# Adaptive-norm attention block with an expert layer: PSUM and the order of TensorE's work dealt anew

## The chip, the cores and the metric

One core of one Trainium2 chip runs the whole program. The time is the device time of one execution in microseconds (us), as the median of several runs. PE is TensorE, DVE is VectorE, ACT is ScalarE, POOL is GpSimd, and SP is the engine that issues most transfers.

## The reference

Two batches of 1024 tokens, 128 features. A small product of a condition gives shifts, scales and gates. Then come causal attention with 16 heads of 8 features, and a layer that chooses one of 8 experts per token.

```python
h = _layernorm(x, axis=-1) * (1 + ca) + sa
q, k, v = (einsum('bsi,io->bso', h, W).reshape(B, S, 16, 8).swapaxes(1, 2) for W in (Wq, Wk, Wv))
q, k = _apply_rope(q), _apply_rope(k)
scores = jnp.where(causal, einsum('bhqd,bhkd->bhqk', q, k) / 8 ** 0.5, -jnp.inf)
out = einsum('bhqk,bhkd->bhqd', softmax(scores, axis=-1), v)
x = x + ga * einsum('bsi,io->bso', out.swapaxes(1, 2).reshape(B, S, D), Wo)
h = _layernorm(x, axis=-1) * (1 + cb) + sb
idx = argmax(einsum('bsd,td->bst', h, sign(tile_sigs)), axis=-1)
x = x + gb * (einsum('bsd,tde->bste', h, W) + b)[token, idx[token]]
```

## The kernel before

**Start.** Four chunks of 512 tokens are normalised, projected to q, k and v and rotated. q and k are split into three bf16 parts each, so that six products of parts (48 rows, with 8 features) give a score to nearly f32 accuracy. The parts go through DRAM into stacks `qs` and `ks`, with heads on two halves of the partitions (rows from 0 and from 64).

**Groups.** 32 pairs of batch and head make 8 groups of 4 heads. Each group has a pass for the row maxima and a pass for the weighted sums. The maxima of group u+1 are computed during the sums of group u, while those of group 0 come before everything. Groups 1 to 6 run in a loop of two groups a round. Group 7 has no maxima beside it; instead the output projection, second norm and routing of the first chunks are put in. The experts of the four chunks follow.

**Maxima.** `max_items` (L46) lists 36 items for a group. Each fills one 512-column bank of `ring` (two banks, item n in bank n % 2) for two heads on one half of the rows: "diag" adds a causal mask by a matmul with `causal_bf` (L411) under four 128-column matmuls, "wide", "two" and "full" have none. DVE reduces the bank into `pmax` (L878 to L888) and `s_free` gives it back. `row_max` (L896) takes the maximum of the parts, POOL splits it into three bf16 parts, PE transposes them into `misc` (L435), ACT copies them to `mt` (L682), and SP brings them into three more rows of `qs`, so that the score matmul subtracts the maximum itself.

**Sums.** The 12 steps k (`STEPS`, L63) are blocks of 128 keys against 512 queries. A step has two score units (`score_unit`, L437), one per pair of heads: two matmuls of 51 rows on the two halves, into one of two pairs of banks of `st` (four banks). ACT takes the exponential of both banks at once (L693) into one of three buffers `prob`. POOL zeroes what is above the diagonal (L1129). `weighted_sum` (L453) multiplies it with `vg` in four f32 matmuls that stand side by side in `pv` (L465), here called a PV, LAG = 2 steps behind. At the end of each 512 queries ACT copies `pv` to `uo` (L700), PE transposes it into `misc` (L472), and DVE divides (`normalise`, L898).

**What sets the order.** Every engine runs its own instructions in order and waits by semaphores. PE's order is that of `group` (L536): `SHARE` (L68) says how many items stand before, between and after the parts of a step. PE waits for `s_free` before an item, for `p_ready` before a score unit (the exponential two units earlier has read the banks), for `masked` and `p_ready` before a PV, and for `u_ready` before the first PV of new queries.

## Time and profile before

| what | us |
|---|---|
| median of 3 runs | 373.93 (371.21 to 374.12) |
| the profiled execution | 375.4 |
| its span in the profile | 373.7 |
| PE, DVE, ACT, POOL busy in it | 313.0, 275.1, 193.2, 117.5 |

The span is the time between the first and the last instruction of the profiled execution. Busy times of different engines overlap. A matmul's duration includes the time until its last result is in PSUM, so the distance between the starts of two matmuls is shorter than the duration of one.

### The profile page before, as it was taken

Reading aid. Unit: us, or ns where it says so; the run is one execution under the profiler, and the core shown is the slowest. Engines: PE = TensorE matmul, PEld = TensorE weight load, DVE = VectorE, ACT = ScalarE, POOL = GpSimd, SP = SyncE. Lnnn points to the kernel's source line nnn. Section 1 sums busy time; section 2 is a strip of 40 time slices with the busy share of each in tenths; the row PEclk is TensorE's granted clock in tenths of the full one; section 3 lists DMA queues with packets and bytes.
Section 4 is the critical chain, followed back from the end, with each engine's and each line's share of the span. In section 5 each row is a group of like instructions: output and inputs, shape, how many; then the busy total and the mean of one; then the engine's idle time right before and its main releaser. Section 6 shows DMA issues by size and latency. Waiting matters only on the chain.

```text
span 373.7 us, 7308 instructions
## 1 busy us (share of the span) xinstructions
PE 313.0 (84%) x2222; PEld 131.5 (35%) x2238; DVE 275.1 (74%) x597; ACT 193.2 (52%) x311; POOL 117.5 (31%) x210
## 2 busy tenths in 40 slices
PE   2884578898998898899899899899889989969693
PEld 2773421321342243243234234234223334525241
DVE  4688589756788788888788888878886213697966
ACT  1143310055667567567567576666757864535320
POOL 5274546090330330241132032033033033060531
PEclk9996865557999999999999999999999976999899
DMA  7025691000110020011011011011000000000101
GB/s 226 22 93 176 200 322 54 3 0 1 46 46 1 13 73 5 3 49 40 0 43 43 1 42 43 1 42 43 1 0 1 1 2 0 2 1 29 30 0 56
DMA packets 20793, 16.41 MB, mean 44 GB/s; under 512 B 2554, under 2 KB 20644, under 8 KB 20772
## 3 DMA queue, kind: packets, MB, share of 16 engines
q1 hardware_dynamic: 20624, 15.76, 13.7%
q10 hardware_dynamic: 148, 0.39, 0.3%
q8 instruction: 11, 0.18, 0.2%
q14 instruction: 10, 0.08, 0.1%
HBM read 8.61 MB, written 7.34 MB: 43 GB/s over the span
## 4 chain that ended last, share of the span: by engine, by line
PE 62%; DVE 24%; issue 5%; ACT 4%; DMA 2%; POOL 1%; SPq 1%; DVEq 0%; ACTq 0%; POOLq 0%
PE ring L406 20%; PE pv L465 17%; PE st L449 7%; DVE pmax L888 6%; PE ring L411 4%; DVE pmax L885 4%; DVE xh L807 3%; PE st L533 3%; ACT prob L693 3%; DVE pmax L878 2%; PE ring L491 1%; PE misc L472 1%; DVE stats L778 1%; PE ring L506 1%; PE st L363 1%
## 5 line engine op out<-in xcount | busy, mean ns | idle before, releaser
L693 ACT ACTIVATE prob<-st 128x1024 f32<-128x1024 f32 (+1 forms) x192 | 149.2, 813 | 85.4 <-PE st L449 83.9
L406 PE MATMUL ring<-ks,qs 48*128 48x128 bf16 (+2 forms) x640 | 107.2, 281 | 29.0 <-DVE pmax L888 13.4
L888 DVE TENSOR_REDUCE pmax<-ring 128x1 f32<-128x512 f32 x128 | 81.5, 685 | 17.9 <-PE ring L406 17.1
L1129 POOL TENSOR_SCALAR_AFFINE_SELECT prob<-prob 128x512 f32<-128x512 f32 x64 | 40.9, 638 | 156.1 <-ACT prob L693 156.1
L465 PE MATMUL pv<-prob,vg 128*32 128x512 f32 (+3 forms) x768 | 84.7, 515 | 0.0
L406 PEld LDWEIGHTS ring<-ks,qs 48*128 48x128 bf16 x640 | 39.9, 98 | 122.5 <-DVE pmax L888 61.4
L449 PE MATMUL st<-qs,ks 51*128 51x512 bf16 (+3 forms) x384 | 81.0, 342 | 1.3 <-ACT prob L693 1.2
L878 DVE TENSOR_REDUCE pmax<-ring 128x4 f32<-128x512 f32 x64 | 43.7, 690 | 18.6 <-PE ring L406 17.1
L882 DVE TENSOR_REDUCE pmax<-ring 128x2 f32<-128x512 f32 x64 | 41.4, 686 | 5.0 <-PE ring L406 4.7
L449 PEld LDWEIGHTS st<-qs,ks 51*128 51x128 bf16 x384 | 25.4, 95 | 15.9 <-ACT prob L693 8.8
L885 DVE TENSOR_REDUCE pmax<-ring 128x4 f32<-128x512 f32 x32 | 21.2, 687 | 5.7 <-PE ring L406 5.5
L533 PE MATMUL st<-wffn_g,h2t 128*128 128x512 f32 x44 | 23.0, 640 | 0.0
L465 PEld LDWEIGHTS pv<-prob,vg 128*32 128x32 f32 x768 | 15.4, 109 | 19.6 <-issue 15.6
L411 PE MATMUL ring<-causal_bf,ident_bf 128*128 128x512 bf16 x48 | 20.4, 424 | 0.4 <-DVE pmax L885 0.3
L1045 POOL TENSOR_TENSOR rstd<-var_eps,mhalf 128x4 f32<-128x4 f32 x8 | 8.2, 1031 | 31.7 <-DVE var_eps L783 31.7
L1167 POOL TENSOR_TENSOR prob<-prob 128x1024 f32<-128x1024 f32 (+2 forms) x9 | 13.0, 1449 | 10.0 <-ACT prob L726 9.5
L807 DVE TENSOR_SCALAR xh<-x,mv,rstd 128x128 f32<-128x128 f32 x16 | 11.6, 784 | 4.8 <-POOL rstd L1045 4.8
L726 ACT ACTIVATE prob<-st,onehot 128x128 f32<-128x128 f32 x32 | 9.1, 369 | 10.6 <-PE st L533 10.5
L363 PE MATMUL st<-wqkv,ht 128*128 128x256 f32 x32 | 11.5, 522 | 3.6 <-ACT ht L647 3.6
L411 PEld LDWEIGHTS ring<-causal_bf,ident_bf 128*128 128x128 bf16 x64 | 6.3, 98 | 21.4 <-issue 13.9
L682 ACT COPY mt<-misc 48x128 bf16<-48x128 bf16 x16 | 4.1, 255 | 18.6 <-PE misc L435 18.6
L1052 POOL TENSOR_TENSOR roped<-rot_a,rot_b 128x512 f32<-128x512 f32 x8 | 10.0, 1268 | 8.6 <-DVE rot_b L832 8.6
(118 smaller groups left out, 292.8 us busy)
## 6 DMA issues: line engine op xcount, KB each, us to landing
parts_dram<-parts SPq DMA_DIRECT2D x8, 384.0 KB, 3.1
qs<-parts_dram SPq DMA_DIRECT2D x32, 96.0 KB, 2.1
ks<-parts_dram SPq DMA_DIRECT2D x32, 96.0 KB, 2.2
parts_dram<-parts SPq DMA_DIRECT2D x8, 256.0 KB, 3.0
x_sb<-in_L_attn_x SPq DMA_DIRECT2D x4, 256.0 KB, 3.5
parts_dram<-parts SPq DMA_DIRECT2D x8, 128.0 KB, 2.4
out_x<-x SPq DMA_DIRECT2D x4, 256.0 KB, 2.3
wffn<-in_L_ffn_W SPq DMA_DIRECT2D x1, 512.0 KB
```

The costliest lines, as they stand in the source:

```text
L406: return pe.matmul(bank[:, col:col + P * w], q[r:r + SROWS, i // CT, pair, P * (i % CT):P * (i % CT) + P], k[r:r + SROWS, j // CT, pair, P ...
L411: pe.matmul(bank, ident_bf[:], causal_bf[:].rearrange("p m k -> p (m k)"), start=True, stop=False)
L449: last = pe.matmul(st[:, 2 * (unit % 2) + half, off:CHUNK], ks[par][r:r + KROWS, j // CT, pair, P * (j % CT):P * (j % CT) + P], qs[par][r: ...
L465: last = pe.matmul(pv[VW * s:VW * s + VW, off:CHUNK], vg[par][:, j, s, :], prob[k % PRING][:, s, off:CHUNK], start=(j == 0), stop=(j == (7 ...
L533: pe.matmul(y_banks[m % len(y_banks)], h2t[e][:, P * t:P * t + P], wffn_g[:, e // 2, 4 * half:4 * half + 4, :].rearrange("p t e -> p (t e) ...
L693: nc.scalar.activation(prob[k % PRING][:, 2 * pair:2 * pair + 2, off:CHUNK], st[:, b0:b0 + 2, off:CHUNK], ACT.Exp, scale=SCALE).then_inc(p ...
L807: last = nc.vector.tensor_scalar(xh[:, t, :], src[:, t, :], mv[:, t, 0:1], rstd[:, t:t + 1], ALU.subtract, ALU.mult)
L878: last = nc.vector.tensor_reduce(pmax[:, hl, half, :, i:i + 2, 0].rearrange("p s i -> p i s"), bank.rearrange("p (i a k) -> p i a k", i=2, ...
L882: last = nc.vector.tensor_reduce(pmax[:, hl, half, :, i, 1], bank.rearrange("p (a k) -> p a k", a=2), AX_X, ALU.max)
L885: last = nc.vector.tensor_reduce(pmax[:, hl, half, :, i0:i1 + 1:i1 - i0, 2].rearrange("p s i -> p i s"), bank.rearrange("p (i a k) -> p i ...
L888: last = nc.vector.tensor_reduce(to(what[0], what[1], 3), bank, AX_X, ALU.max)
L1129: nc.gpsimd.affine_select(out=d, in_=d, compare_op=ALU.is_ge, fill=0.0, base=0, pattern=[[0, GH], [1, P]], channel_multiplier=-1).then_inc ...
```

## The change

PSUM's eight banks are dealt anew. `ring` has four banks, used as two pairs; `st` has three single banks; `pv` stays; `misc` is gone. Its transposes of maxima now go into the next bank of `st`, and its transposes of sums take a turn in `ring`.

- **Maxima.** 18 units instead of 36 items. A unit fills both banks of a pair, one for each half of the rows, matmul by matmul in turn (`both`), and DVE reads 1024 columns in one instruction.
- **Scores.** 36 fills of 512 columns instead of 24 units of 2x128 to 2x512. A narrow block shares its bank with another: 384 columns of one with 128 of another, or 256 of two heads. Fill n goes to bank n % 3, and waits until exponential n - 3 is done.
- **Exponentials.** 36 of 512 columns, each into one of 12 slots of `prob`. PVs are 10 per group; two of them hold 4 more matmuls of 128 columns.
- **Order.** 18 beats of two fills. `UNITS_AT` says how many units stand ahead of a beat's fills, `PV_AT` and `PV_NEXT` which PV follows them. The transposes of sums stand before unit 6 (those of the group before) and at the end of beat 17. The copy of the lower maxima stands before exponential 7 and that of the next upper ones before 31; the copies of sums stand before 7 and 32.

```diff
+def score_fills():
+    fills, blocks = [], []
+    for c in (1, 0):
+        for j in range(CT * c + 1):
+            blocks.append([(c, j, [(len(fills) + s, 0) for s in range(GH)])])
+            fills += [[(c, j, s, 0)] for s in range(GH)]
+        j = CT * c
+        blocks.append([(c, j + 1, [(len(fills) + s, 0) for s in range(GH)]), (c, j + 3, [(len(fills) + s, 3 * P) for s in range(GH)])])
+        fills += [[(c, j + 1, s, 0), (c, j + 3, s, 3 * P)] for s in range(GH)]
+        blocks.append([(c, j + 2, [(len(fills) + s % 2, 2 * P * (s // 2)) for s in range(GH)])])
+        fills += [[(c, j + 2, h, 0), (c, j + 2, 2 + h, 2 * P)] for h in range(2)]
...
+NFHI, NBHI = 26, 7
+SB = 3
+PB = 12
...
+UNITS_AT = [2] + [1] * 16 + [0]
+PV_AT = {3: 0, 5: 1, 7: 2, 9: 3, 12: 4, 14: 5, 15: 6, 17: 7}
+PV_NEXT = {1: 8, 2: 9}
+LO_MAX_AT, HI_MAX_AT = 7, 31
+LO_COPY_AT, HI_COPY_AT = 7, 32
+LO_SUMS_AT = 6
...
+RING = {"first": [*range(NU), "own"],
+        "mid": [*range(LO_SUMS_AT), "before", *range(LO_SUMS_AT, NU), "own"],
+        "last": ["before", "own", "end"]}
...
-        st = psum("st", [P, 4, CHUNK])
-        ring = psum("ring", [P, 2, CHUNK])
+        st = psum("st", [P, SB, CHUNK])
+        ring = psum("ring", [P, 4, CHUNK])
         pv = psum("pv", [P, CHUNK])
-        misc = psum("misc", [P, CHUNK])
...
-        prob = [sb(f"prob{i}", [P, GH, CHUNK]) for i in range(PRING)]
+        prob = sb("prob", [P, PB, CHUNK])
...
+            def max_unit(u, a, par, n):
+                kind, *what = UNITS[n]
...
+                pe.wait_ge(s_free, ring_count(u, n) + 1)
+                at = ring_bank(u, n)
+                banks = [ring[:, at, :], ring[:, at + 1, :]]
+                def both(col, pair, i, j, w, start=True, stop=True):
+                    for half in range(2):
+                        r = HALF * half
+                        last = pe.matmul(banks[half][:, col:col + P * w], q[r:r + SROWS, i // CT, pair, P * (i % CT):P * (i % CT) + P],
+                                         k[r:r + SROWS, j // CT, pair, P * (j % CT):P * (j % CT + w)], start=start, stop=stop)
+                    return last
...
+            def max_transpose(a, par, hl, bank, *waits):
                 u = 2 * a + par
-                waits = [(mparts_ready, 2 * u + (1 if hl else 2))]
-                if isinstance(u, int) and u < 2 and (hl or u == 0):
-                    if u or not hl:
-                        waits.append((mt_ready, 2 if hl else 1))
-                else:
-                    waits.append((att_ready, 2 * u - (2 if hl else 1)))
-                held_by(pe, const_done, 1, *waits)
-                pe.transpose(misc_bf[0:GH * 3 * CT, :], msp[hl][:].rearrange("p f k s i -> p (f k s i)"), ident_bf[:]).then_inc(mtp_full, 1)
-            def score_unit(a, par, k, pair):
-                c, j = STEPS[k]
+                held_by(pe, const_done, 1, (mparts_ready, 2 * u + (1 if hl else 2)), *waits)
...
+                pe.wait_ge(p_ready, NF * u + n + 1)
+                for c, j, s, col in FILLS[n]:
+                    r, off = HALF * (s % 2), max(0, P * j - CHUNK * c)
+                    last = pe.matmul(st[:, n % SB, col:col + CHUNK - off], ks[par][r:r + KROWS, j // CT, s // 2, P * (j % CT):P * (j % CT) + P],
+                                     qs[par][r:r + KROWS, c, s // 2, off:CHUNK], start=True, stop=True)
...
+            def weighted_sums(a, par, b):
                 u = 2 * a + par
-                off = max(0, P * j - CHUNK * c)
-                if k == 0:
+                if b == 0:
                     pe.wait_ge(vg_ready, u + 1)
-                if j == 0:
-                    pe.wait_ge(u_ready, 2 * u + (1 - c))
-                if P * j >= CHUNK * c:
-                    pe.wait_ge(masked, 8 * u + (k - 4) + 1)
-                pe.wait_ge(p_ready, 2 * NS * u + 2 * k + 2 + 2)
-                for s in range(GH):
-                    last = pe.matmul(pv[VW * s:VW * s + VW, off:CHUNK], vg[par][:, j, s, :], prob[k % PRING][:, s, off:CHUNK],
-                                     start=(j == 0), stop=(j == (7 if c else 3)))
+                if b in (0, NBHI):
+                    pe.wait_ge(u_ready, 2 * u + (1 if b else 0))
+                pe.wait_ge(p_ready, NF * u + LAST_FILL[b] + 1 + SB)
+                if BLOCKS[b][0][1] >= CT * BLOCKS[b][0][0]:
+                    pe.wait_ge(masked, len(MASKS) * u + MASKS_TO[b])
+                for c, j, at in BLOCKS[b]:
+                    off = max(0, P * j - CHUNK * c)
+                    for s, (f, col) in enumerate(at):
+                        last = pe.matmul(pv[VW * s:VW * s + VW, off:CHUNK], vg[par][:, j, s, :], prob[:, f % PB, col:col + CHUNK - off],
+                                         start=(j == 0), stop=(b in (NBHI - 1, NB - 1)))
...
+            def sum_transposes(u, c, at):
+                v, what = at
                 pe.wait_ge(u_ready, 2 * u + (2 - c))
+                pe.wait_ge(s_free, ring_count(v, what) + (2 if stage(v) == "last" else 1))
...
+                for b in range(BEATS):
+                    for _ in range(UNITS_AT[b] if more else 0):
+                        if n == LO_SUMS_AT and not first:
+                            sum_transposes(u - 1, 0, (u, "before"))
+                        max_unit(u, na, npar, n)
                         n += 1
-                for k in range(NS):
-                    items(SHARE[k][0])
-                    score_unit(a, par, k, 0)
-                    items(SHARE[k][1])
-                    if k >= LAG:
-                        weighted_sum(a, par, k - LAG)
-                    elif not first:
-                        weighted_sum(a + par - 1, 1 - par, NS + k - LAG)
-                    items(SHARE[k][2])
-                    score_unit(a, par, k, 1)
-                    items(SHARE[k][3])
-                    if k == 1:
-                        max_transpose(a, par, 0)
-                    if k == 3 and not first:
-                        pe.wait_ge(mt_ready, 2 * u + 2)
-                        sum_transposes(u - 1, 0)
-                    if k == 9 and more:
-                        max_transpose(na, npar, 1)
-                    if k == 11:
-                        pe.wait_ge(*((mt_ready, 2 * u + 3) if more else (att_ready, 2 * u)))
-                        sum_transposes(u, 1)
+                    if b == LO_SUMS_AT and not more:
+                        sum_transposes(u - 1, 0, (u, "before"))
+                    for f in (2 * b, 2 * b + 1):
+                        if f == LO_MAX_AT + 1:
+                            pe.wait_ge(mt_ready, 2 * u + 2)
+                        if f == HI_MAX_AT + 1 and more:
+                            pe.wait_ge(mt_ready, 2 * u + 3)
+                        score_fill(a, par, f)
+                        if f == LO_MAX_AT:
+                            max_transpose(a, par, 0, (f + 1) % SB, (p_ready, NF * u + f + 2))
+                        if f == HI_MAX_AT and more:
+                            max_transpose(na, npar, 1, (f + 1) % SB, (p_ready, NF * u + f + 2))
+                    if b in PV_NEXT and not first:
+                        weighted_sums(a + par - 1, 1 - par, PV_NEXT[b])
+                    if b in PV_AT:
+                        weighted_sums(a, par, PV_AT[b])
+                    if b == BEATS - 1:
+                        sum_transposes(u, 1, (u, "own"))
...
+                before, b = prob_free(n)
+                if not (before and isinstance(u, int) and u == 0):
+                    act.wait_ge(pv_done, NB * (u + before) + b + 1)
+                act.wait_ge(st_full, NF * u + n + 1)
+                nc.scalar.activation(prob[:, n % PB, :], st[:, n % SB, :], ACT.Exp, scale=SCALE).then_inc(p_ready, 1)
...
+                    if n == LO_COPY_AT and not first:
+                        copy_sums(u - 1, 0)
+                    if n == LO_MAX_AT:
+                        copy_max(a, par, 0, (n + 1) % SB)
+                    if n == HI_MAX_AT and more:
+                        copy_max(a + par, 1 - par, 1, (n + 1) % SB)
+                    if n == HI_COPY_AT:
+                        copy_sums(u, 1)
+                    probabilities(a, par, n)
...
+                nc.vector.tensor_reduce(dst, src, AX_X, ALU.max).then_inc(s_free, 1)
```

PE in the middle of group 0 (`ring` maxima, `st` scores, `pv` sums), before, steps 2 and 3:

```order
L465 MATMUL pv<-prob,vg 32x512 x4
L406 MATMUL ring<-ks,qs 128x128 x8
L449 MATMUL st<-qs,ks 128x512 x2
L406 MATMUL ring<-ks,qs 128x512
L449 MATMUL st<-qs,ks 128x512 x2
L406 MATMUL ring<-ks,qs 128x512
L465 MATMUL pv<-prob,vg 32x512 x4
L406 MATMUL ring<-ks,qs 128x512 x2
```

And now, beats 3 to 5:

```order
L497 MATMUL st<-qs,ks 128x512 x2
L485 MATMUL st<-ident_bf,msp 48x128
L513 MATMUL pv<-prob,vg 32x512 x4
L460 MATMUL ring<-ks,qs 128x512 x2
L497 MATMUL st<-qs,ks 128x512 x2
L460 MATMUL ring<-ks,qs 128x512 x2
L497 MATMUL st<-qs,ks 128x512 x2
L513 MATMUL pv<-prob,vg 32x512 x4
```

Between two PVs stood two single items around the score units; now two maxima stand together ahead of each two fills, and every second beat has no PV. The transpose of maxima stands directly ahead of the first PV.

PE where the lower half's diagonal maxima meet the narrow blocks in group 0, before:

```order
L411 MATMUL ring<-causal_bf,ident_bf 128x512
L406 MATMUL ring<-ks,qs 128x128 x4
L465 MATMUL pv<-prob,vg 32x256 x4
L411 MATMUL ring<-causal_bf,ident_bf 128x512
L406 MATMUL ring<-ks,qs 128x128 x4
L449 MATMUL st<-qs,ks 128x512 x2
```

And now:

```order
L467 MATMUL ring<-causal_bf,ident_bf 128x512 x2
L460 MATMUL ring<-ks,qs 128x128 x8
L497 MATMUL st<-qs,ks 128x256 x4
L513 MATMUL pv<-prob,vg 32x512 x4
L467 MATMUL ring<-causal_bf,ident_bf 128x512 x2
L460 MATMUL ring<-ks,qs 128x128 x8
```

Both masks of a unit stand together ahead of eight small matmuls.

ACT in group 0, around its copies, before:

```order
L693 ACTIVATE prob<-st 128x1024 x2
L693 ACTIVATE prob<-st 128x2x384
L700 COPY uo<-pv 128x512
L693 ACTIVATE prob<-st 128x2x384
L693 ACTIVATE prob<-st 128x2x256
L682 COPY mt<-misc 48x128
L693 ACTIVATE prob<-st 128x2x256
```

And now:

```order
L734 ACTIVATE prob<-st 128x512 x24
L726 COPY mt<-st 48x128
L734 ACTIVATE prob<-st 128x512
L741 COPY uo<-pv 128x512
L734 ACTIVATE prob<-st 128x512 x4
```

The copy of maxima and the copy of sums now stand one exponential apart.

## Rows read from the trace of the kernel before

**Rows 1.** The page, busy us of each engine over the whole span.
```profile
PE 313.0 (84%) x2222; PEld 131.5 (35%) x2238; DVE 275.1 (74%) x597; ACT 193.2 (52%) x311; POOL 117.5 (31%) x210
```
**Rows 2.** Windows by stage: stretch, its us, busy (x count), granted clock, DMA.
```profile
43.50:74.40 30.90, 25.00 (x97) 9.01 (x100) 24.92 (x40) 2.64 (x5) 12.05 (x13) 0.57 0.42 136
74.40:108.10 33.70, 30.46 (x222) 10.00 (x226) 23.84 (x39) 19.61 (x27) 14.66 (x23) 0.78 0.05 13
108.10:286.80 178.70, 162.02 (x1442) 58.71 (x1452) 146.16 (x252) 118.15 (x168) 42.33 (x103) 1.00 0.09 26
286.80:318.50 31.70, 28.97 (x209) 12.32 (x209) 8.79 (x38) 20.89 (x31) 8.39 (x15) 0.84 0.01 1
318.50:373.70 55.20, 41.32 (x137) 20.19 (x137) 40.90 (x132) 18.28 (x57) 17.18 (x14) 0.96 0.07 20
```
**Rows 3.** Timeline of one step in group 3: start us, us.
```profile
180.14 1.06 PE L465 MATMUL pv<-prob,vg 128*32 128x512 f32 x8
181.14 0.39 PE L406 MATMUL ring<-ks,qs 48*128 48x512 bf16 x2
181.37 0.38 PE L449 MATMUL st<-qs,ks 51*128 51x512 bf16 x2
181.56 1.89 DVE L888 TENSOR_REDUCE pmax<-ring 128x1 f32<-128x512 f32 x3
...
181.79 1.93 ACT L693 ACTIVATE prob<-st 128x1024 f32<-128x1024 f32 x2 [0.73 <-PE st L449]
...
182.31 0.39 PE L406 MATMUL ring<-ks,qs 48*128 48x512 bf16 x1 [0.56 <-DVE pmax L888]
...
182.91 0.39 PE L406 MATMUL ring<-ks,qs 48*128 48x512 bf16 x1
183.22 1.07 PE L465 MATMUL pv<-prob,vg 128*32 128x512 f32 x8
```
**Rows 4.** Groups by form, 108.1 to 286.8 us: busy us, mean ns, idle before.
```profile
L693 ACT ACTIVATE prob<-st 128x1024 f32<-128x1024 f32 x72 | 72.6, 1028 | 35.9 <-PE st L449 35.0
L888 DVE TENSOR_REDUCE pmax<-ring 128x1 f32<-128x512 f32 x96 | 61.1, 684 | 13.4 <-PE ring L406 13.3
...
L693 ACT ACTIVATE prob<-st 128x512 f32<-128x512 f32 x24 | 14.3, 597 | 12.2 <-PE st L449 12.2
L700 ACT COPY uo<-pv 128x512 f32<-128x512 f32 x12 | 7.1, 589 | 1.2 <-PE pv L465 1.2
```
**Rows 5.** Timeline of ACT, two exponentials back to back.
```profile
187.25 0.60 ACT L693 ACTIVATE prob<-st 128x512 f32<-128x512 f32 x1 [1.13 <-PE st L449]
...
187.74 0.38 ACT L693 ACTIVATE prob<-st 128x256 f32<-128x256 f32 x1
```
**Rows 6.** Timeline of PE, a diagonal item and the PV after it.
```profile
168.05 0.39 PE L411 MATMUL ring<-causal_bf,ident_bf 128*128 128x512 bf16 x1
168.37 0.39 PE L406 MATMUL ring<-ks,qs 48*128 48x128 bf16 x4
168.70 0.64 PE L465 MATMUL pv<-prob,vg 128*32 128x256 f32 x8
```
**Rows 7.** Chain of waits: start us, us, engine, tile, line.
```profile
179.09 0.59 PE misc L472 x4
189.29 0.57 PE pv L465 x8
...
284.77 1.96 DMA qs<-mt
```
**Rows 8.** Reduces of the start (timeline) and the first PV (chain).
```profile
54.52 11.02 DVE L888 TENSOR_REDUCE pmax<-ring 128x1 f32<-128x512 f32 x16 [0.17 <-PE ring L406]
...
82.20 1.86 PE pv L465 x8
```
**Rows 9.** Windows in group 7, columns as in rows 2.
```profile
298.00:302.00 4.00, 2.65 (x22) 0.44 (x14) 1.62 (x8) 3.25 (x5) 2.49 (x4) 1.00 0.00 0
...
306.00:310.00 4.00, 4.00 (x28) 2.19 (x20) 0.70 (x4) 2.72 (x4) 0.64 (x1) 0.50 0.00 0
```

More of the change, by code:

```diff
@@ new lines, with stage @@
+BEATS = NF // 2
+UNITS_AT = [2] + [1] * 16 + [0]
[4 more added lines that the diff above has]
+LO_SUMS_AT = 6
+assert sum(UNITS_AT) == NU and sorted([*PV_AT.values(), *PV_NEXT.values()]) == list(range(NB))
+RING = {"first": [*range(NU), "own"],
+        "mid": [*range(LO_SUMS_AT), "before", *range(LO_SUMS_AT, NU), "own"],
+        "last": ["before", "own", "end"]}
+def stage(u):
+    return {0: "first", GROUPS - 1: "last"}.get(u, "mid") if isinstance(u, int) else "mid"
@@ L75, in held_by, with ring_count, ring_bank @@
+def ring_count(u, what):
+    if u is None:
+        return what
+    return (NU if stage(u) == "first" else 2 * NU + 1 + (NU + 2) * (u - 1)) + RING[stage(u)].index(what)
+def ring_bank(u, what):
+    if stage(u) == "last":
+        return 2
+    n = what if u is None else (0 if stage(u) == "first" else 1) + RING[stage(u)].index(what)
+    return 2 * (n % 2)
 def held_by(engine, always, count, *waits):
@@ L437, in score_unit, with score_fill @@
-            def score_unit(a, par, k, pair):
-                c, j = STEPS[k]
+                held_by(pe, const_done, 1, (mparts_ready, 2 * u + (1 if hl else 2)), *waits)
+                pe.transpose(st[:, bank, 0:64].bitcast(BF16)[0:GH * 3 * CT, :], msp[hl][:].rearrange("p f k s i -> p (f k s i)"),
+                             ident_bf[:]).then_inc(mtp_full, 1)
+            def score_fill(a, par, n):
                 u = 2 * a + par
-                unit = 2 * k + pair
-                if k == 0 and pair == 0:
+                if n == 0:
@@ L442, in score_unit @@
                     pe.wait_ge(m_in[par][1], 32 * (a + 1))
-                if k == 8 and pair == 0:
+                if n == NFHI:
                     pe.wait_ge(m_in[par][0], 32 * (a + 1))
-                pe.wait_ge(p_ready, 2 * NS * u + unit + 1)
-                off = max(0, P * j - CHUNK * c)
-                for half in range(2):
-                    r = HALF * half
-                    last = pe.matmul(st[:, 2 * (unit % 2) + half, off:CHUNK], ks[par][r:r + KROWS, j // CT, pair, P * (j % CT):P * (j % CT) + P],
-                                     qs[par][r:r + KROWS, c, pair, off:CHUNK], start=True, stop=True)
+                pe.wait_ge(p_ready, NF * u + n + 1)
@@ L863, in _, with max_unit @@
                     split(c)
-            def max_item(a, par, n):
-                kind, half, what = ITEMS[n]
-                v = 2 * a + par
-                dve.wait_ge(s_full, NI * v + n + 1)
-                bank = ring[:, n % 2, :]
+            def max_unit(u, n):
+                kind, *what = UNITS[n]
+                dve.wait_ge(s_full, ring_count(u, n) + 1)
+                at = ring_bank(u, n)
+                both = ring[:, at:at + 2, :]
                 hl = 1 if n < NHI else 0
-                t0 = CT * hl
-                def to(i, pair, part):
-                    return pmax[:, hl, half, pair, i - t0, part:part + 1]
+                i = what[0] - CT * hl
@@ L1137, in group @@
                     copy_v(u + 1, 1 - par)
-                for k in range(4, NS):
-                    mask(a, par, k)
-                    if k == 7 and more:
+                else:
+                    power(var2, rstd2, 0)
+                for m in range(len(MASKS)):
+                    mask(a, par, m)
+                    if m == 3 and more:
                         split_max(a + par, 1 - par, 1)
-                    if not more and k in (4, 10):
-                        power(var2, rstd2, (k - 4) // 6)
+                    if m == 4 and not more:
+                        power(var2, rstd2, 1)
             split_max(0, 0, 1)
```

285 lines of the change are left out of this document (124 added, 161 removed).

## The prediction

> **What bounds the kernel now.** I read the busy times first: PE 313 us of 373.7, DVE 275, ACT 193 [rows 1]. No engine is full, so order matters. Then the busy time by stage, cut where the first score matmul of a group starts [rows 2]: maxima of group 0 alone from 43.5 to 74.4 (half clock for most of it, 0.57 in the mean), group 0 33.7 us (0.78), groups 1 to 6 178.7 us, which is 29.8 each at full clock, group 7 31.7 us (0.84), the experts 55.2. Of the six groups, 178.7 us, each us of a period counts sixfold: that is the stage to work out.
>
> The timeline of one step k of such a group [rows 3] shows what sets its pace. A PV (four f32 matmuls side by side) starts at 180.14 and gives PE back at 181.14: 1.00. Two maxima follow together, at 181.14, and the scores 0.23 later. DVE starts at 181.56, 0.42 after the maxima, and takes 0.69; only then, at 182.31, is one of two ring banks free. The next is free 0.60 later, PE starts it at 182.91, and 0.31 after that the next PV at 183.22. So a step is 0.42+0.69+0.06+0.60+0.31+1.00 = 3.08, and holds one PV, four maxima (2.4 us of DVE) and four heads' scores. PE waits for DVE (idle 0.56 at 182.31), and DVE has nothing left while PV runs. The loop is through both engines. Two heads' matmuls, on different halves of the rows, run together: x2 in 0.39, and the next starts 0.22 to 0.23 after them.
>
> **The change, part by part.** Prices of single things:
> - A 1024-column maximum is not in this trace. At most it costs twice a 512 one, 2x0.68 = 1.37, and at least what ACT takes for 1024, 1.03 [rows 4]. ACT's 1024 form is 0.17 below two of 512, so a fixed part of about 0.15 falls away on DVE: I take 1.22 long, 1.13 from start to start (0.60 for 512 in rows 3, less a fixed part spared). The Trainium skill (VectorE: DVE Perf Modes, The TRN2 errata) has a fixed term near 150 cycles beside one element a cycle, an estimate of 1.22 as well; no run here shows it. DVE per group: 18x1.13 + 1.6 for row maxima and normalising = 22, against 36x0.60+1.6 = 23.2.
> - Exponentials: 24 of four widths become 36 of 512 columns at 0.60; back to back they start 0.49 apart [rows 4, 5]. 36x0.49 + 1.5 of copies = 19.1 per group, against 18.4 (12 at 0.91, as 1.93 for two in rows 3 gives, the rest by their widths). Hidden unless something waits for one of them.
> - The mask fill and its four 128-column matmuls take 0.32 + 0.33 for one half [rows 6]. Now both masks come first and the halves alternate, so the eight small ones should run in pairs: 0.32+0.21+0.25..0.33 = 0.8 against 1.30. Four diagonal units per group: 2 us less of PE.
> - A PV joined of 384 and 128 columns costs 1.0 as one of 512; one of 256 costs 0.57, a set of transposes 0.59 [rows 7].
> - PSUM for scores: four banks in two pairs become three single ones. A fill may start when the exponential three before it is done. From a fill's start ACT starts 0.42 later (181.37 to 181.79, [rows 3]), takes 0.60, and PE sees it 0.05 later: 1.07 to 1.08 between a fill and the one three after it.
>
> Now two beats in the middle of a group, one without PV, one with. Both fills of the plain beat start at t. PE goes on: the next unit's pair at t+0.22, the PV beat's first fill at t+0.44 (its bank has long been free). Its second fill uses the bank of the plain beat's first: t+1.08. Then 0.32 to PV, 1.00 of PV, 0.22 of the next unit: t+2.62 is the next plain beat. DVE needs 2x1.13 = 2.26 in that, ACT 4x0.49 = 1.96, PE's own work is 2.2. So one PV, four maxima and four fills take 2.62, where they took 3.08. The wait that was for DVE goes, and what is late next is ACT, through the third score bank.
>
> The whole period, by the same rule, from the fills of beat 10:
> - to the fills of beat 15: second fill of beat 11 at 1.08; beat 12's diagonal unit waits for DVE to 1.47 and takes 0.78; fills, PV 1.00 to 3.57; diagonal unit to 4.35; fills of beats 13 and 14, the last at 5.43; PV 1.0 to 6.75; a pair: 7.0.
> - to fill 35: transposes of maxima, PV of 256, a unit (8.26), then ACT in a row: copy of maxima, exponential 31, copy of sums (0.59), exponential 32; fill 35 needs that one: 9.7.
> - PV 1.32, sum transposes 0.58, diagonal unit 0.78, normalising on DVE, diagonal unit: fill 0 of the next group at 13.3. DVE idles near 2.5 us here.
> - Beats 1 to 3 with PVs of 1.0 and 0.57 to 17.3; then the maxima's transpose waits for exponential 5 and PV of beat 3 for the copy of sums, which ACT has behind exponential 6: PE starts it at 18.6, 0.9 lost. Fills of beat 4 at 19.8.
> - Beat 5 has transposes and the shared ring slot (DVE done with unit 5 at 21.2): fills of beat 6 at 23.0; two pairs of beats at 2.62: 28.3.
> So 28.3 against 29.8: 6x1.5 = 8.9 us off.
>
> The rest. **Start:** the eight full items in a row, 16 reduces in 11.02 [rows 8], become 8x1.13 = 9.0; of the diagonals two of 1.4 replace four of 1.08 at half clock; but group 0's first fill now stands behind four items' worth of maxima, not one: it comes at about 71.7 instead of 74.4, 2.7 off. **Group 0:** two units are ahead already, and the first PV comes 4.4 after the first fill, now 7.8 (82.20, [rows 8]). The mean clock of 0.78 over 33.7 us [rows 2] puts its rise near 89, some 7 us after that PV, and I let it rise as long after the new one. Until then a PV costs 1.86 [rows 8]. By the same steps 30.0 against 33.7: 3.7 off. **Group 7** has no maxima: fills, PVs (9.1), transposes and projections in an order that waits for ACT in beats 3, 10, 16. I get 32.4 at full clock; now it is 31.7, of which some 10 at half clock (a mean of 0.84, [rows 2]). If the clock falls again, 1 to 3 more: I take 2.0 on. **Experts:** the same six banks' worth; 0. DMA: a group's maxima travel 1.96 us [rows 7] once issued, and the fill that needs them comes 5 after their copy; stacks are loaded from fill 25 and needed 9 later: hidden. If that cover went, at most 1 us per group.
>
> Sum: -8.9-2.7-3.7+2.0 = -13.3. The profiled execution took 375.4 (373.7 span and 1.7 around it), so 362.1 on its terms; the median of the runs is 373.9, 1.5 lower: 360.6, said as 361.
>
> **The rivals.**
> A: DVE sets the pace. If second fills don't hold PE up (the three banks suffice because ACT comes sooner than I take), a group goes towards DVE's 22 plus the 2.5 it idles at the boundary and 1.3 elsewhere: 26. For it: DVE has 0.36 spare per pair of beats only. Against: 0.42+0.60+0.05 are all rows, and PE is served in order. Time: -13.3 - 6x2.3 = 347. The Trainium skill (TensorEngine Tiling (Array Packing), PSUM Bottleneck) says that tiling speeds up TensorE but not PSUM evacuation, which would make DVE the bound; in this trace DVE's 24.4 of 29.8 does not yet bear that out.
> B: No gain in the six groups. Every beat gains a wait I took as none: 0.08 in each of 18 makes 1.5. For it: ACT gets 12 more instructions a group and PE waits for each fill alone. Against: a wait that is long met costs nothing in rows 3 (0.22 from pair to pair). Time: 361+8.9 = 370.
> C: Slower. PE's clock falls inside the groups. Place: the boundary, beats 16 to 3, where PE waits for ACT and for the copies of sums. The clock did fall in group 7, from 1.00 to 0.50, after a stretch in which PE was busy 2.65 of 4.00 us [rows 9]. [...] Decided by whether PE's busy share at the boundary stays at that of 108 to 287 (162.0 of 178.7) or nears that of 298 to 302.
>
> **How the numbers follow.** Forecast 0.57 (its own range 355 to 367), A 0.16, B 0.17, C 0.10. The range 349 to 374 takes in A's and B's times and leaves out C. A measurement of this kernel tells about 1% from no change, so faster is below 370.2: all of the forecast and A and some of B (a little under a fifth of it), 0.76; same: most of B, 0.13; slower, C and a bad B, 0.11.
>
> **What would show it.** Right: the same line of the loop repeats every 28.3 us; PVs in mid-group start 2.62 apart; PE waits for ACT before the second fill of a PV beat, and hardly for DVE; DVE's reduce reads 1.22; the first PV of a group waits 0.9 for the copy of sums. Wrong: reduces back to back without gaps (A); clock below 1.00 between groups 1 and 6 (C); a PV spacing over 2.9, or fills of a plain beat not together (B); reduces near 1.37, which DVE's spare 0.36 would just not cover and which would add 0.1 per pair of beats.

## The result and the profile after

| kernel | median, us | runs |
|---|---|---|
| before | 374.02 (371.21 to 375.61) | 4 |
| after | 360.71 (358.07 to 363.09) | 4 |

The ratio is 0.965, with a 95% interval of 0.956 to 0.974. The time is 0.3 us from the forecast of 361. The profiled execution of after is its fastest, 358.07, with a span of 356.4, so it stands 17.3 below the one of before, while the medians stand 13.3 apart. Some executions of a kernel take over 1.5% longer than its fastest one, at a lower granted clock; below, medians and ratios go by the others, and the number and the range of all runs stand beside them.

The page's busy times of after, as in [rows 1]:

```profile
PE 285.0 (80%) x2238; PEld 118.2 (33%) x2238; DVE 259.7 (73%) x453; ACT 195.6 (55%) x407; POOL 115.9 (33%) x210
```

PE is 28 us less busy, DVE 15 less, ACT 2 more. By stage, cut again where a group's first score matmul starts (columns as in [rows 2]):

```profile
43.20:71.20 28.00, 17.45 (x117) 6.46 (x119) 23.60 (x23) 2.64 (x5) 13.28 (x19) 0.64 0.46 151
71.20:98.90 27.70, 25.26 (x222) 8.08 (x216) 21.66 (x23) 19.23 (x39) 14.45 (x23) 0.93 0.10 30
98.90:266.30 167.40, 147.06 (x1438) 50.53 (x1433) 134.59 (x142) 120.09 (x240) 40.05 (x98) 1.00 0.09 25
266.30:299.60 33.30, 27.25 (x218) 10.75 (x217) 9.01 (x39) 21.78 (x43) 8.23 (x15) 0.95 0.00 1
299.60:356.40 56.80, 42.80 (x141) 21.15 (x137) 40.35 (x129) 18.23 (x57) 17.16 (x14) 0.93 0.07 19
```

Maxima of group 0 end 3.2 us sooner (71.2 for 74.4). Group 0 takes 27.7 for 33.7, at a clock of 0.93 for 0.78. Groups 1 to 6 take 167.4 for 178.7. Group 7 takes 33.3 for 31.7, the experts 56.8 for 55.2. That is -3.2-6.0-11.3+1.6+1.6 = -17.3.

A pair of beats in the middle of a group, from PV to PV, as in [rows 3] (a PV stands as x8, since each of its four f32 matmuls leaves two records):

```profile
163.81 1.06 PE L513 MATMUL pv<-prob,vg 128*32 128x512 f32 x8
...
164.81 0.39 PE L460 MATMUL ring<-ks,qs 48*128 48x512 bf16 x2
...
165.04 0.38 PE L497 MATMUL st<-qs,ks 51*128 51x512 bf16 x2
...
165.24 2.36 DVE L926 TENSOR_REDUCE pmax<-ring 128x2 f32<-128x1024 f32 x2 [0.29 <-PE ring L460]
165.26 0.38 PE L460 MATMUL ring<-ks,qs 48*128 48x512 bf16 x2
...
165.45 2.06 ACT L734 ACTIVATE prob<-st 128x512 f32<-128x512 f32 x4 [0.45 <-PE st L497]
165.48 0.38 PE L497 MATMUL st<-qs,ks 51*128 51x512 bf16 x1
...
166.10 0.39 PE L497 MATMUL st<-qs,ks 51*128 51x512 bf16 x1 [0.25 <-ACT prob L734]
...
166.42 1.06 PE L513 MATMUL pv<-prob,vg 128*32 128x512 f32 x8
```

The PV starts at 163.81, 166.42 and (outside these rows) 169.03: 2.61 apart, where they were 3.08 apart. Within it: a unit at 164.81, both fills of the plain beat from 165.04 on (one row, x2), the next unit at 165.26, a fill at 165.48, and then PE waits 0.25 for ACT until 166.10, when the bank that the plain beat's first fill took is free again. That fill is followed by the PV 0.32 later. DVE reads two units in 2.36 and then has a gap of 0.25 to 0.29; ACT's four exponentials take 2.06.

The maxima of all groups as one group by line, as in [rows 4]:

```profile
L926 DVE TENSOR_REDUCE pmax<-ring 128x2 f32<-128x1024 f32 (+2 forms) x144 | 170.3, 1221 | 30.5 <-PE ring L460 29.6
```

The 1024-column maximum takes 1221 ns. Waits of after in groups 1 to 5, one row per pair (engine, tile, line of the one that waits, and of what it waits for; us, times, longest):

```profile
PEld st L497 <- ACT prob L734: 20.2, 34, 0.9
...
DVE pmax L926 <- PE ring L460: 16.0, 32, 1.6
...
PEld ring L460 <- DVE pmax L926: 6.5, 10, 0.8
```

PE now waits most for ACT's exponentials, 20.2 us by its weight loads, and 6.5 for DVE. It is DVE that has to wait for PE's units (16.0). The diagonal unit and what follows, as in [rows 6]:

```profile
171.74 0.60 PE L467 MATMUL ring<-causal_bf,ident_bf 128*128 128x512 bf16 x2
172.28 0.40 PE L460 MATMUL ring<-ks,qs 48*128 48x128 bf16 x8
172.51 0.38 PE L497 MATMUL st<-qs,ks 51*128 51x256 bf16 x4
```

The two mask fills (171.74, x2) and the eight small matmuls (172.28, x8) take 0.77 together for both halves, where one half took 0.65. The first PV of a group, and the copy of sums it waits for:

```profile
159.88 0.58 ACT L741 COPY uo<-pv 128x512 f32<-128x512 f32 x1
...
160.56 1.06 PE L513 MATMUL pv<-prob,vg 128*32 128x512 f32 x8 [0.84 <-ACT uo L741]
```

### The profile page after: what moved, and what is told of

It is laid out like the page before. It is cut to its first block, busy times and chain, and to the rows that moved or that the text cites. A ratio compares the mean times of both kernels' runs of the same rounds, so it can differ in the third digit from the quotient of the medians.

```text
span 356.4 us, 7191 instructions
## 1 busy us (share of the span) xinstructions
PE 285.0 (80%) x2238; PEld 118.2 (33%) x2238; DVE 259.7 (73%) x453; ACT 195.6 (55%) x407; POOL 115.9 (33%) x210
## 4 chain that ended last, share of the span: by engine, by line
PE 55%; DVE 22%; ACT 11%; issue 6%; DMA 2%; POOL 1%; ACTq 1%; SPq 0%; DVEq 0%; POOLq 0%
PE pv L513 19%; PE st L497 10%; ACT prob L734 9%; DVE pmax L926 8%; PE ring L460 8%; PE ring L467 4%; DVE xh L847 3%; PE st L582 3%; PE ring L582 2%; PE ring L523 2%; DVE stats L818 1%; ACT uo L741 1%; PE ring L540 1%; DVE rot_b L872 1%; DVE x L1047 1%
## 5 line engine op out<-in xcount | busy, mean ns | idle before, releaser
L926 DVE TENSOR_REDUCE pmax<-ring 128x2 f32<-128x1024 f32 (+2 forms) x144 | 170.3, 1221 | 30.5 <-PE ring L460 29.6
L734 ACT ACTIVATE prob<-st 128x512 f32<-128x512 f32 x288 | 152.7, 601 | 70.5 <-PE st L497 70.3
L513 PE MATMUL pv<-prob,vg 128*32 128x512 f32 (+3 forms) x768 | 80.5, 508 | 5.8 <-ACT uo L741 5.8
L497 PE MATMUL st<-qs,ks 51*128 51x512 bf16 (+3 forms) x384 | 73.7, 330 | 14.0 <-ACT prob L734 13.7
L460 PE MATMUL ring<-ks,qs 48*128 48x128 bf16 (+2 forms) x640 | 59.5, 276 | 13.2 <-DVE pmax L926 12.8
L460 PEld LDWEIGHTS ring<-ks,qs 48*128 48x128 bf16 x640 | 22.2, 97 | 73.3 <-issue 49.7
L513 PEld LDWEIGHTS pv<-prob,vg 128*32 128x32 f32 x768 | 17.3, 110 | 28.8 <-issue 28.1
L582 PE MATMUL st<-wffn_g,h2t 128*128 128x512 f32 x34 | 18.3, 654 | 0.0
L939 DVE RECIPROCAL rden<-ring 128x16 f32<-128x16 f32 x16 | 4.1, 254 | 18.3 <-PE ring L523 18.3
L726 ACT COPY mt<-st 48x128 bf16<-48x128 bf16 x16 | 4.1, 254 | 13.3 <-PE st L485 13.3
L582 PE MATMUL ring<-wffn_g,h2t 128*128 128x512 f32 x20 | 10.8, 649 | 0.0
L523 PE MATMUL ring<-ident,uo 128*128 128x128 f32 x64 | 10.4, 285 | 0.0
```

The costliest lines, as they stand in the source:

```text
L460: last = pe.matmul(banks[half][:, col:col + P * w], q[r:r + SROWS, i // CT, pair, P * (i % CT):P * (i % CT) + P], k[r:r + SROWS, j // CT, ...
L497: last = pe.matmul(st[:, n % SB, col:col + CHUNK - off], ks[par][r:r + KROWS, j // CT, s // 2, P * (j % CT):P * (j % CT) + P], qs[par][r:r ...
L513: last = pe.matmul(pv[VW * s:VW * s + VW, off:CHUNK], vg[par][:, j, s, :], prob[:, f % PB, col:col + CHUNK - off], start=(j == 0), stop=(b ...
L523: last = pe.transpose(bank[:, P * t:P * t + P], uo[c][:, P * t:P * t + P], ident[:])
L582: pe.matmul(y_banks[m % len(y_banks)], h2t[e][:, P * t:P * t + P], wffn_g[:, e // 2, 4 * half:4 * half + 4, :].rearrange("p t e -> p (t e) ...
L734: nc.scalar.activation(prob[:, n % PB, :], st[:, n % SB, :], ACT.Exp, scale=SCALE).then_inc(p_ready, 1)
```

## Experiments

Ratios compare with before on the same chip, where it had 374.3, 374.0 or 375.2. The signed number is the difference of medians to after, 360.71, which was not run again beside them; its four runs spread over 5.0 us, so that 1 or 2 us say little by themselves. "Period" is the distance between the starts of one group's first PV (as 160.56 above) and the next group's, at full clock where nothing else is said; that of after is 28.17 to 28.20.

**Two reduces in place of one.** Each unit is read by two maxima of 512 columns.

```diff
-nc.vector.tensor_reduce(dst, src, AX_X, ALU.max).then_inc(s_free, 1)
+nc.vector.tensor_reduce(dst[:, 0], src[:, 0], AX_X, ALU.max)
+nc.vector.tensor_reduce(dst[:, 1], src[:, 1], AX_X, ALU.max).then_inc(s_free, 1)
```


> The changed kernel, with each unit of maxima read by two 512-column reduces instead of one of 1024. My theory (the pace in mid-group is set by the wait of a PV beat's second fill for ACT; DVE has slack there): a pair of beats stays at 2.61 us, since DVE then needs 2x1.20 of it; only where PE waits for a unit's read (some four places in a group) it is 0.07 later. Groups 1 to 6 go from 28.2 to 28.5 us each, the whole +1 to +3 us. Rival (the gain comes from DVE's 144 spared fixed parts): 18x0.07 = 1.2 us per group and as much at the start come back, +9 us and more.

Measured: 362.21 (362.15 to 363.97), ratio 0.969 (0.960 to 0.978); +1.5. PVs in mid-group stay 2.61 apart, the period is 28.30 to 28.33. DVE in one pair of beats:

```profile
166.49 0.69 DVE L926 TENSOR_REDUCE pmax<-ring 128x1 f32<-128x512 f32 x1 [0.22 <-PE ring L460]
...
168.30 0.68 DVE L927 TENSOR_REDUCE pmax<-ring 128x1 f32<-128x512 f32 x1
169.10 0.69 DVE L926 TENSOR_REDUCE pmax<-ring 128x1 f32<-128x512 f32 x1
```

The four reduces fill 166.49 to 168.98 and the next comes at 169.10. DVE just had the room. In the profile the first fill of group 0 comes 0.8 later than in after (72.07 for 71.23), and groups 1 to 6 take 0.8 more. So reading 1024 columns at once is worth some 1.5 us of the 13.3, which the medians alone could not tell from nothing; most of the gain isn't from there.

**Two score banks.** `st` keeps its shape, but fills use two banks in turn.

```diff
-SB = 3
+SB = 2
```


> The changed kernel with scores going round two of st's banks instead of three (the third lies idle). My theory: both fills of a PV beat now wait, the second until 0.42+0.60+0.05+0.49 = 1.57 us after the plain beat's fills, so a pair of beats goes from 2.61 to 3.1, and a group from 28.2 to 31 to 32: +18 to +28 us. Rival (three banks are more than is needed, DVE or PE's own work sets the pace): under +3 us.

Measured: 393.58 (4 runs, 393.07 to 406.36); +33. The mid-group pair:

```profile
183.03 1.06 PE L513 MATMUL pv<-prob,vg 128*32 128x512 f32 x8
...
184.66 2.16 ACT L734 ACTIVATE prob<-st 128x512 f32<-128x512 f32 x4 [0.94 <-PE st L497]
...
185.32 0.87 PE L497 MATMUL st<-qs,ks 51*128 51x512 bf16 x2 [0.47 <-ACT prob L734]
...
186.12 1.07 PE L513 MATMUL pv<-prob,vg 128*32 128x512 f32 x8
```

PVs 3.09 apart (183.03 to 186.12), with PE waiting 0.47 for ACT ahead of the fills of the PV beat. The period is 31.7 to 31.9 at full clock, as expected; every second one takes 33.1, at a mean clock of 0.95. Five periods from 111.74 to 273.13 are 161.4, 4.1 each above after, and 25 for six. The direction was as expected, the size was not: the rest lies in group 0 (34.1 us at a clock of 0.82) and in group 7 (38.1 at 0.86). The order of the new kernel needs its third score bank more than any other part that was taken away. This isn't what the bank gained over before, which had four score banks in two pairs.

**One half of the rows after the other.** Diagonal and wide units issue all matmuls of one half, then those of the other; units of one matmul per half keep their order, and so does all that is summed.

```diff
-for pair in range(2):
-    if kind == "wide":
-        last = both(
+for half in range(2):
+  for pair in range(2):
+    if kind == "wide":
+        last = mm(half, ...)
```


> The changed kernel with a unit's matmuls in the old order: all of one half of the rows, mask included, then all of the other. My theory: a diagonal unit costs 1.30 of PE again instead of 0.8, a wide one 0.32 instead of 0.22; two to four of the diagonals lie on the path, so a group takes 1.0 to 2.0 us more, the whole +7 to +14; mid-group pairs of beats with full units stay at 2.61. Rival (PE's own work is hidden behind DVE and ACT, matmul order is free): under +2 us.

Measured: 371.36 (10 runs, 371.09 to 378.08), ratio 0.996 (0.991 to 1.001); +10.7. The mid-group pair stays at 2.60 to 2.61, the period is 29.4.

```profile
165.43 0.40 PE L460 MATMUL ring<-ks,qs 48*128 48x128 bf16 x4
165.76 0.39 PE L467 MATMUL ring<-causal_bf,ident_bf 128*128 128x512 bf16 x1
166.08 0.39 PE L460 MATMUL ring<-ks,qs 48*128 48x128 bf16 x4
```

A mask fill and its four matmuls take 0.65 per half again (165.43 to 166.08), as in [rows 6]. By stage, columns as in [rows 2]:

```profile
75.40:107.80 32.40, 30.48 (x213) 10.03 (x217) 21.95 (x22) 19.53 (x39) 13.51 (x22) 0.75 0.09 26
107.80:282.30 174.50, 152.29 (x1426) 57.12 (x1436) 135.45 (x142) 120.08 (x240) 40.05 (x98) 1.00 0.08 24
282.30:314.40 32.10, 25.73 (x218) 10.47 (x217) 8.98 (x39) 21.68 (x43) 8.22 (x15) 1.00 0.00 1
```

Groups 1 to 6 take 7.1 more than in after (174.5 for 167.4), both at full clock, and that is the order's doing alone. The first fill of group 0 comes 4.2 later (75.4 for 71.2) and group 0 takes 4.7 more (32.4 for 27.7), at a clock of 0.75 for 0.93; how much of these 8.9 is the order and how much the clock isn't taken apart. Group 7 and the experts, whose code is that of after, take 1.2 and 1.6 less at a higher clock. Nothing that the change did for scores is undone here, and the pairs of beats still take 2.61; yet the time is within the measurement of before. So the change needed the alternation of halves for its gain: without it, groups 1 to 6 keep 4.2 of their 11.3, and the whole 0.4%.

**PV between the two fills of its beat.** The PV goes ahead of the second fill, which waits for ACT anyway.

```diff
+if f % 2 and b in PV_NEXT and not first:
+    weighted_sums(a + par - 1, 1 - par, PV_NEXT[b])
+if f % 2 and b in PV_AT:
+    weighted_sums(a, par, PV_AT[b])
 score_fill(a, par, f)
```
The calls behind both fills are gone.


> The changed kernel with each PV put between the two fills of its beat instead of after them. My theory: the second fill's bank comes free while PV runs, so a pair of beats is no longer 1.08+0.32+1.00+0.22 = 2.62 but what DVE needs, 2x1.14 = 2.3, and groups take 26.3 to 27.2 instead of 28.2; group 7 loses waits too: the whole -7 to -14 us. Rival (that wait is only where time shows up, and DVE or ACT comes late by as much instead, or the later second fill starves ACT): within 3 us of the changed kernel.

Measured: 367.38 (6 runs, 367.20 to 382.82), ratio 0.982 (0.970 to 0.994); +6.7. A miss. The profiled execution took 376.08, at a mean clock of 0.879, where the three around 367.38 had 0.900 to 0.904, so their clock need not have fallen as often as the rows below show. In mid-group PVs are 2.39 apart, as expected; but the first periods, at full clock, are 28.3, not shorter than those of after.

```profile
130.35 1.07 PE L513 MATMUL pv<-prob,vg 128*32 128x512 f32 x8 [1.47 <-issue]
...
131.94 0.26 ACT L726 COPY mt<-st 48x128 bf16<-48x128 bf16 x1 [1.69 <-PE st L485]
```

The PV at 130.35 waited 1.47 (for the copy of sums of 129.66), and the fill, the maxima's transpose (L485, 131.66) and ACT's copy of it now queue behind this wait: ACT idles 1.69. PE thins out at this place in each group, and in the later ones the clock falls behind it:

```profile
128.00:132.00 4.00, 2.54 (x30) 0.91 (x22) 2.15 (x2) 2.29 (x6) 0.40 (x1) 1.00 0.00 0
132.00:136.00 4.00, 3.73 (x26) 1.23 (x24) 3.09 (x5) 2.85 (x7) 0.00 (x0) 1.00 0.01 3
...
156.00:160.00 4.00, 2.58 (x30) 0.84 (x27) 2.56 (x3) 2.63 (x5) 0.40 (x1) 1.00 0.00 0
160.00:164.00 4.00, 3.89 (x17) 1.42 (x20) 2.62 (x4) 2.41 (x5) 0.00 (x0) 0.58 0.01 3
164.00:168.00 4.00, 4.00 (x24) 0.73 (x16) 2.04 (x3) 2.08 (x5) 0.00 (x0) 0.56 0.00 0
```

PE was busy 2.58 of 4.00 us, and in the next stretches the granted clock is 0.58 and 0.56, which is half speed for most of them. The periods that follow are 30.7, for 28.3. A group earlier PE was busy 2.54 of 4.00 us at the same place, and the clock stayed at 1.00; so the thin stretch alone doesn't say whether the clock falls, and what else decides isn't known here. This is what rival C of the prediction described, at its place, in a kernel that waits longer there.

**The copies of sums ahead of one exponential more.**

```diff
-LO_COPY_AT, HI_COPY_AT = 7, 32
+LO_COPY_AT, HI_COPY_AT = 6, 33
```
The lower copy comes one earlier, the upper one later.


> The changed kernel with ACT's copies of sums moved by one exponential: the lower half's ahead of exponential 6 instead of 7, the upper half's ahead of 33 instead of 32. My theory (the first PV of each half waits for these copies, 0.84 us in each group before the upper one, and fill 35 waits for exponential 32 behind the copy): a group goes from 28.2 to 27.2 to 27.6, the whole -4 to -7 us. Rival (the time is lost elsewhere once PV starts earlier, to DVE or to the next wait for ACT): within 2 us.

Measured: 354.49 (354.02 to 356.48), ratio 0.950 (0.944 to 0.957); -6.2. The period is 27.47, the first PV of a group waits 0.22 in place of 0.84. That wait is the one for the lower copy, so by the trace the lower copy brings 0.62 of the 0.71 that a period lost, and the upper one at most the rest.

**PV between the fills, but not in beats 3 and 15.** There, where a PV begins or ends new queries, it stays behind both fills. Against the kernel with PVs between all fills:

```diff
-if f % 2 and b in PV_AT:
+if f % 2 and b in PV_AT and b not in (3, 15):
     weighted_sums(a, par, PV_AT[b])
```


> As the run with each PV between the two fills of its beat, but in beats 3 and 15, where the maxima's transpose follows the second fill, PV stands behind the fills as in the changed kernel. There a group stayed at 28.3 at full clock, though pairs of beats took 2.39: ACT sat 1.7 us behind the transpose of beat 3, which stood behind that PV, and in some groups the clock fell to half. Theory (that chain ate the gain): mid-group pairs 2.39, a group 27.2 to 27.8, the whole -2 to -6 us against the changed kernel, with no fall of the clock inside groups 1 to 6, since the stretch with PE busy 2.5 of 4 us is gone. Rival (DVE at 2x1.18 per pair is the next bound and takes the gain back by beat 12; what is saved in beats 5 to 10 is waited for there): a group stays within 0.3 of 28.2.

Measured: 355.10 (353.93 to 355.67), ratio 0.950 (0.944 to 0.956); -5.6. The mid-group pair is 2.39, the period 27.6 to 27.8, and the clock stays at 1.00 in groups 1 to 6. So the miss above came from these two beats (they were changed together), and the idea holds elsewhere.

**Both together,** `LO_COPY_AT, HI_COPY_AT = 6, 33` with the last one.


> The two together: PV between the fills except in beats 3 and 15, and the copies of sums ahead of exponentials 6 and 33. Theory: the two waits are of different places and add up, a group takes 26.2 to 27.0, the whole -8 to -12 us against the changed kernel. Rival (DVE is next): no more than the better of the two alone.

Measured: 354.05 (4 runs, 353.94 to 359.48), ratio 0.954 (0.943 to 0.964); -6.7, no addition that the runs can tell, as the rival said. The period is 27.9 to 28.1, and one of them 29.5: the clock fell in that group, at the end of a stretch from 204 to 208 us in which PE was busy 2.64 of 4.00 us.

```profile
150.22 0.58 ACT L743 COPY uo<-pv 128x512 f32<-128x512 f32 x1
...
150.93 1.07 PE L513 MATMUL pv<-prob,vg 128*32 128x512 f32 x8 [1.02 <-ACT uo L743]
```

The PV at 150.93 is the first of the lower queries (beat 17), and it waits 1.02 for the copy of the upper sums at 150.22, which is now behind one exponential more and now stands ahead of a fill.

**Two ways to put this right.** The first keeps the PVs as in the last two, and moves only the lower copy:

```diff
-LO_COPY_AT, HI_COPY_AT = 7, 32
+LO_COPY_AT, HI_COPY_AT = 6, 32
```


> This has the PVs between the fills except in beats 3 and 15, and the copy of the lower sums ahead of exponential 6, but leaves the copy of the upper sums ahead of exponential 32. In the run with both edits PV 7 of beat 17 waited 1.02 for the copy of the upper sums... that is, PE waited at 150.93 behind a copy that ACT had done only after exponential 32 of a fill issued behind PV 7's neighbours. Theory (the placement of that one copy spoiled the addition): the wait of 0.9 at the first PV stays away and so does the 1.02, the period at full clock becomes 26.9 to 27.4, the whole 350 to 353. Rival (DVE, at 2x1.18 of a mid-group pair of 2.39, and ACT carry any gain away): period 27.7 to 28.0 as before, the whole 354 to 357.

Measured: 352.26 (352.19 to 352.42, before 375.18), ratio 0.940 (0.935 to 0.945); -8.5. The period is 27.1 to 27.3. This has the lowest median, 6.0% below before, where the change alone gives 3.5%. The second moves both copies, and leaves the PV behind both fills in beat 17 too (`b not in (3, 15, 17)`):


> This has both copies moved (ahead of exponentials 6 and 33) and the PVs between the fills except in beats 3, 15 and 17, where they stand behind both. Theory: PV 7 of beat 17 then stands behind fill 35 and the copy of sums is early enough, so the wait of 1.02 goes and the period at full clock is 27.0 to 27.4, the whole 350 to 353. Rival (DVE and ACT carry any gain away): 27.7 to 28.0 and 354 to 357.

Measured: 353.51 (350.56 to 354.15), ratio 0.944 (0.939 to 0.949); -7.2. The wait is 0.16, yet the period is 27.6 to 27.8: the theory fell in the period, which is that of the rival, while the time lies between the two. The traces show where the period is lost:

```profile
149.62 0.39 PE L497 MATMUL st<-qs,ks 51*128 51x256 bf16 x2 [0.47 <-ACT prob L736]
...
150.16 1.06 PE L513 MATMUL pv<-prob,vg 128*32 128x512 f32 x8 [0.16 <-ACT uo L743]
...
151.16 0.65 PE L523 MATMUL ring<-ident,uo 128*128 128x128 f32 x4
```

The PV of beat 17 now stands behind that beat's second fill (149.62), and with it behind PE's wait for the exponential. In the first version it goes ahead of that fill, at 149.23, and the transposes behind both start at 150.55 for 151.16: 0.61, which is the difference between the two periods here (27.79 and 27.19). Up to this beat the two kernels run alike.

In the first, mid-group, DVE has next to no gap left:

```profile
135.44 7.14 DVE L928 TENSOR_REDUCE pmax<-ring 128x2 f32<-128x1024 f32 x6 [0.50 <-PE ring L460]
```

Six maxima in 7.14, 1.18 from start to start, where ten in a row at the start are 1.13 apart, and two of them are nearly the 2.39 of the pair. Here DVE is busy almost without a break in mid-group, so it is what holds the pair. What else the period costs still lies at the boundaries.

**Extra work for PE at the start.** One matmul more, 128 by 512, behind each of units 2 to 16 of group 0, into `pv`, which nothing reads before it is written anew.

```diff
+if 1 < n < NU - 1:
+    ...
+    pe.matmul(pv[:], ident_bf[:], causal_bf[:].rearrange("p m k -> p (m k)"), start=True, stop=True)
```


> The changed kernel with one more matmul of 128 rows and 512 columns into the unused bank of pv behind each of the start's units 2 to 16; its result is read by nothing. It asks what the clock is worth at the start. Theory (how soon TensorE's clock rises decides group 0, and makes most of the spread of 358 to 363 us between runs): the clock is full before the first PV, group 0's first fill comes no later, group 0 takes 26 to 27 us instead of 27.7 to 31, the whole -1 to -4 us, with a spread under 2. Rival (more matmuls don't raise it, or cost as much as it gives): within 1 us or slower.

Measured: 360.11 (4 runs, 355.88 to 362.32), ratio 0.960 (0.952 to 0.969); -0.6, no difference that the runs can tell. The mean clocks were 0.927 to 0.949 (after: 0.908 to 0.941), and the spread was no narrower. In the profiled execution (362.32) group 0 took 28.8 at a clock of 0.86.

## Why the prediction was right, step by step

| term | forecast | measured (profiled executions) |
|---|---|---|
| maxima of group 0 | -2.7 | -3.2 |
| group 0 | -3.7 | -6.0 |
| groups 1 to 6 | -8.9 | -11.3 |
| group 7 | +2.0 | +1.6 |
| experts | 0 | +1.6 |
| sum | -13.3 | -17.3 |

**The pair of beats.** The forecast was 2.62, with PE waiting for ACT before the second fill of a PV beat, and it is 2.61 with that wait of 0.25. Its bound, 1.08 from a fill to the one three later, is borne out by the two-bank kernel, where the pair goes back to 3.09. But the pair is not where most of the gain lies: with one half after the other it is 2.61 as well, and the period 29.4.

**DVE.** 1.22 long and 1.13 from start to start were taken, and they are 1221 ns and 1.13 (two in 2.36; ten in 11.40 in the start). The Trainium skill (VectorE: DVE Perf Modes, The TRN2 errata) has a fixed term near 150 cycles beside one element a cycle, measured on operations that read SBUF, and the trace agrees for this read of PSUM, at 1221 ns for 1024 columns. The 120 cycles that its table has for reading PSUM would make an estimate of 1.19, which the trace does not bear out. Two reduces in its place cost 1.5 us, so this term had room, as forecast.

**Diagonal units.** 0.8 was taken, and it is 0.77. The forecast put this as 2 us less of PE per group, and didn't say how much of the gain hung on it. The kernel with one half after the other shows it: 1.2 for each of six groups, 7.1 of the 11.3 that they gained, and up to 8.9 in the start and group 0, where the clock was lower too. This holds for the diagonal and the wide units together, which were not tried apart.

**Period.** 28.3 was forecast and 28.17 to 28.20 came, with the wait at the first PV (0.9, measured 0.84). The six groups gained 11.3 and not 8.9: five periods are 0.1 shorter each, and the sixth, from the first fill of group 6 at 239.77 to that of group 7 at 266.30, is 26.5, 1.8 less than forecast. By the cut at the first fill two diagonal units (0.77 each) stand ahead of it in groups 1 to 6, and none ahead of it in group 7, which has no maxima beside it. The forecast counted six like periods.

**Group 0** was mis-sized, by its clock. The forecast let it rise 7 us after the first PV. Windows of after (columns as above):

```profile
66.00:70.00 4.00, 2.40 (x23) 0.96 (x24) 3.61 (x5) 0.00 (x0) 0.20 (x1) 0.80 0.03 7
70.00:74.00 4.00, 3.67 (x28) 1.30 (x28) 3.72 (x4) 2.10 (x5) 3.75 (x6) 0.78 0.00 0
74.00:78.00 4.00, 3.81 (x25) 0.91 (x24) 2.34 (x3) 2.09 (x5) 4.00 (x4) 0.65 0.01 3
78.00:82.00 4.00, 3.69 (x26) 0.89 (x26) 3.54 (x4) 3.22 (x7) 1.16 (x2) 0.92 0.00 0
```

It was partly up from 66 on (0.80), and full from about 79, 4 after the first PV of 75.24. That doesn't repeat: in the version with the lowest median, with the same start, the clock was 0.84 from 71.2 to 98.0. With the same group 0, the kernel with extra work at the start took 28.8 for it at 0.86, nearer to the 30.0 that was forecast with half clock for some 11 of them. The other runs of after have spans of 359.1, 361.4 and 358.8 at mean clocks of 0.922, 0.908 and 0.927, for 356.4 at 0.941. The profiled execution of after is 2.6 below its median and that of before 1.4 above its own, which is the 4.0 between -17.3 and -13.3. So the median agrees with the forecast more closely than the stages of this one execution do, and that is in part luck.

**Group 7** took 1.6 more, for 2.0 forecast, and hides two things of opposite sign. Its code is the same in several of the kernels. With one half after the other (shown above) it took 32.1 at a clock of 1.00, where the forecast had 32.4; after took 33.3 at 0.95; and the kernel with two reduces:

```profile
268.00:303.90 35.90, 29.85 (x218) 11.97 (x217) 9.21 (x39) 21.80 (x43) 8.26 (x15) 0.86 0.00 1
```

Before took 31.7 at 0.84 [rows 2]. So at nearly the clock of before the new order costs about 4 us (an estimate from these two rows), and the lower clock costs 3.8 of the 35.9. The forecast took 2.0 on, a fall of the clock counted in; the order cost more than that, and the better clock of the profiled execution of after gave 2.6 back. That 1.6 came so near 2.0 is luck.

**Experts** were put at nothing, and took 1.6 more. Two things changed there, the banks and the clock, and it isn't the banks. Two of the experiments have it unchanged, the first one half after the other:

```profile
314.40:369.60 55.20, 41.29 (x141) 20.48 (x137) 40.34 (x129) 18.24 (x57) 17.17 (x14) 0.95 0.07 20
```

and the one with PVs between all fills:

```profile
314.00:374.40 60.40, 46.61 (x141) 23.78 (x137) 40.34 (x129) 18.23 (x57) 17.17 (x14) 0.84 0.06 18
```

With after's banks they take 55.2 us at 0.95, 56.8 at 0.93 (after) and 60.4 at 0.84; before took 55.2 at 0.96. The time goes with the granted clock. What sets that clock, near 0.93 in most kernels with this code, was not tried.

**The rivals.** A (DVE sets the pace) fell: a gap of 0.25 to 0.29 is left in each pair. Its time of 347 also lies below the 349 at which the stated range begins, though the prediction says that the range takes it in. The Trainium skill (TensorEngine Tiling (Array Packing), PSUM Bottleneck) warns that tiling does not speed up evacuation; in after that isn't yet the bound, and in mid-group of the version with the lowest median, with six reduces in a row, it is. B (0.08 more in each beat) fell, at periods of 28.2. C (the clock falls between groups) fell for after, at a mean of 1.00 from 98.9 to 266.3, but the kernel with PVs between all fills shows that it happens, and its price, 2.4 us a group. One more slip stands among the signs: a reduce of 1.37 would start some 1.28 after the one before, as 1.22 goes with 1.13, and two of them, 2.56, would have fitted into the pair of 2.62.

## What to carry to other kernels

In an engine that runs in order, count the time from a fill of a bank to the fill that may use it again, and compare it with what stands between them: going back from three score banks to two cost 33 us, a dearer reader 1.5. Put matmuls on different halves of the rows next to each other, down to the smallest, since a mask fill with its four small ones took 0.65 for each half alone and 0.77 for both together. After such a change, look for the copy that others wait for, and move it by one place, one copy at a time: moving two was worth 6 us, most of it the lower one's, and after the next edit the upper one's move cost 0.7 to 0.8 a group (27.9 to 28.1 for 27.1 to 27.3).
